# A decoder layer: the softmax denominators of the cross-attention spread by 8 products with 128 weight columns instead of 32 with 32

**Trace summary.** How to read it: one execution, slowest core, us unless ns; L and a number is a source line. 1 busy time by engine, 2 the same in 40 slices (tenths; PEclk the granted TensorE clock), 3 DMA queues, 4 the chain that set the end, 5 groups by cost and what they waited for, 6 DMA issues and landing times.

```text
span 786.4 us, 21767 instructions
## 1 busy us (share of the span) xinstructions
PE 736.3 (94%) x8278; PEld 624.1 (79%) x8278; DVE 564.7 (72%) x2038; ACT 475.9 (61%) x1110; POOL 349.8 (44%) x418
## 2 busy tenths in 40 slices
PE   9899989999999999999997772999999999999996
PEld 7777778888888888888886661888888888888654
DVE  4356478898889888888988885566666666665497
ACT  2666676777777777766775430666666666664133
POOL 0112023434543553356235775455555555565143
PEclk9999999999999999999999995999999999999999
DMA  7422122433443343334211433888888888772996
GB/s 260 143 73 102 63 102 70 135 122 103 148 134 119 109 149 120 125 116 132 94 55 70 136 142 132 258 270 269 259 291 283 267 289 283 247 240 84 403 409 257
DMA packets 69355, 138.84 MB, mean 177 GB/s; under 512 B 10881, under 2 KB 41089, under 8 KB 67202
## 3 DMA queue, kind: packets, MB, share of 16 engines
q1 hardware_dynamic: 52018, 97.97, 38.6%
q0 software_dynamic: 12864, 35.28, 12.0%
q10 hardware_dynamic: 4368, 4.20, 1.5%
HBM read 89.53 MB, written 47.87 MB: 175 GB/s over the span
## 4 chain that ended last, share of the span: by engine, by line
PE 81%; DVE 7%; DMA 5%; issue 2%; POOL 2%; ACT 2%; SPq 1%; ACTq 0%; DVEq 0%
PE banks L611 13%; PE banks L341 11%; PE banks L631 7%; PE banks L414 4%; PE banks L446 4%; PE banks L391 3%; PE banks L437 3%; PE banks L382 3%; PE banks L427 3%; PE banks L523 3%; PE banks L550 3%; PE banks L399 3%; PE banks L563 3%; DMA w_expert_tile<-y 3%; PE banks L515 2%
## 5 line engine op out<-in xcount | busy, mean ns | idle before, releaser
L1452 POOL DMA_INDIRECT y<-yb_tile,idcol_tile x140 | 134.2, 959 | 106.2 <-DVE yb_tile L1291 99.8
L611 PE MATMUL banks<-xbT_tile,wgu_tile 128*128 128x128 f32 x1024 | 136.3, 277 | 0.0
L611 PEld LDWEIGHTS banks<-xbT_tile,wgu_tile 128*128 128x128 f32 x1024 | 125.5, 193 | 0.1
L1291 DVE SCALAR_TENSOR_TENSOR yb_tile<-banks,rowsb_tile 128x256 f32<-128x256 f32 x140 | 67.7, 484 | 80.3 <-PE banks L631 52.1
L968 ACT ACTIVATE wgu_tile<-w_expert_tile 128x512 f32 x128 | 79.8, 623 | 22.3 <-issue 22.2
L1429 POOL DMA_INDIRECT routed<-row_tile,idx_tile x64 | 62.5, 977 | 67.1 <-PE banks L459 51.5
L631 PE MATMUL banks<-w_expert_tile,hb_tile 128*128 x256 | 78.3, 388 | 0.6 <-DVE hb_tile L1278 0.6
L956 ACT ACTIVATE gb_tile<-banks 128x128 f32<-128x128 f32 x140 | 38.8, 277 | 63.7 <-PE banks L611 57.0
L1404 POOL TENSOR_TENSOR rs_tile<-ve_tile,half_neg_tile 128x2 f32<-128x2 f32 x16 | 11.1, 693 | 144.5 <-DVE ve_tile L1080 144.5
L1423 POOL DMA_INDIRECT routed<-row_tile,idx_tile x64 | 61.6, 963 | 28.3 <-issue 18.8
L341 PE MATMUL banks<-const_tile,rowsb_tile 128*128 128x128 f32 x280 | 55.1, 279 | 5.8 <-DMA rowsb_tile<-routed 5.5
(11 more groups left out here) (244 smaller groups left out, 1812.7 us busy)
## 6 DMA issues: line engine op xcount, KB each, us to landing
w_early_tile<-w_expert SPq DMA_DIRECT2D x48, 384.0 KB
rowsb_tile<-routed SPq DMA_DIRECT2D x128, 129.0 KB, 3.3
w_expert_tile<-y SPq DMA_DIRECT2D x15, 1024.0 KB, 14.0
w_expert_tile<-w_expert SPq DMA_DIRECT2D x16, 768.0 KB, 4.6
cT_tile<-ctxT SPq DMA_DIRECT2D x16, 384.0 KB, 3.1
routed<-zrow_tile SPq DMA_DIRECT2D x16, 258.0 KB, 3.6
xT_tile<-xT SPq DMA_DIRECT2D x16, 256.0 KB, 2.9
x_sb_tile<-x SPq DMA_DIRECT2D x16, 256.0 KB, 3.2
```

Of the source, the lines that this page charges most:

```text
L611: m = e.matmul(o[:, h * P:(h + 1) * P], wgu[s % WG][:, k * D + h * EI:k * D + (h + 1) * EI], xbT[s % 2][:, k * P:(k + 1) * P], start=k == ...
L1291: e.scalar_tensor_tensor(yb[s % YS][:, :], bank[6 + s % 2][:, 0:D], rowsb[s % ROWS][:, D:D + 1], rowsb[s % ROWS][:, 0:D], ALU.mult, ALU.ad ...
L1452: e.indirect_dma_start(y, bass.IndirectOffsetOnAxis(ap=idcol[n % ROWS][:, :], axis=0), yb[n % YS][:, :], None).then_inc(SEM[f"st_y{n % YS} ...
```

**Starting point.**

| | before |
|---|---|
| median of three executions | 787.9 us |
| the profiled execution's own time | 788.31 us |
| its span in the profile | 786.4 us |
| TensorE matmuls, busy | 736.3 us (94%), 8278 records |
| TensorE weight loads, busy | 624.1 us (79%), 8278 records |
| VectorE / ScalarE / GpSimd, busy | 564.7 / 475.9 / 349.8 us |
| share of TensorE in the chain that ended last | 81% |

**Reference program.**

```python
scores = jnp.einsum('bnqhd,bnkhd->bnhqk', qh, kh) / np.sqrt(hd)
attn = jax.nn.softmax(scores, axis=-1)
out = jnp.einsum('bnhqk,bnkhd->bnqhd', attn, vh).reshape(b, seq, e)
return out @ out_proj_w.T + out_proj_b
```

**Modification.** For each of the four blocks of 64 tokens and each half of the channels, one product with 128 weight columns replaces four products with 32 columns each, which wrote to 32 rows each of the same bank. The weights, the moving tile and what lands in the bank are the same; so are the waits and the signal at the end. There are 8 products for each sequence instead of 32.

```diff
                     for g in range(DK):
                         at = slice(g * S + t * P + a * CH, g * S + t * P + (a + 1) * CH)
-                        for j in range(4):
-                            dims = (2 * t + a) * D + g * P + 32 * j
-                            m = e.matmul(bank[3][32 * j:32 * j + 32, at], c("spread")[:, dims:dims + 32], rden[:, :],
-                                         start=True, stop=True)
+                        dims = (2 * t + a) * D + g * P
+                        m = e.matmul(bank[3][:, at], c("spread")[:, dims:dims + P], rden[:, :], start=True, stop=True)
             m.then_inc(SEM["p_spread"], 1)
```

**Outcome.** The kernel now needs 0.95% more time.

The kernel after takes 796.27 us (median of ten executions, 793.29 to 798.05) beside 788.04 us of the kernel before in the same rounds. The ratio is 1.0095, with a 95% interval of 1.0077 to 1.0113: slower by about 7.5 us (the two medians lie 8.2 us apart). The granted clock of TensorE was 0.981 of full speed in both profiled executions.

A forecast was written before the change was run, and what follows sets the result against it. The prediction took TensorE, running without a gap in the attention part with the spread on the chain in all 16 sequences, as the bound. It summed 787.9 + 10.6 - 3.5 = 795.0 us, range 791.5 to 799.0.

The forecast's parts named there:

- the step from column groups to whole weights: At the query projection (line 446): costs about 0.15 us now and only moves ahead of the spread.
- The price of a pass: In the spread: 16 passes at the router's 0.101 us, 1.62 us against 0.96; 10.6 us more in all.
- the stalls would go: TensorE's 3.8 us of standstill inside five sequences' spreads goes for the most part, about 3.5 us back.
- late instructions: The reading of TensorE's stalls (3.8 us together, longest 1.64) where hundreds of small matmuls and loads follow each other.
- nothing is lost at VectorE: After the spread: VectorE reads some 0.6 us after its old end, output projection later still; no further loss.
- The way to a time that is not slower: In the spread: passes take half the router's, 16 fit into the old 0.96 us, stalls go; 784 us.

**Why the prediction came near, and which of its steps failed.**

- **The main cause.** A "pass" here is one of the two records of an fp32 product. Eight products with 128 weight columns take longer than 32 with 32 columns because a whole weight load costs 0.111 us and can't be hidden behind 64 moving columns, which need only 0.055 us. The new spread takes 1.93 us in every sequence, of which about 0.15 us is the step from column groups to whole weights that the next matmuls paid before. With half of the moving columns the pass stayed at 0.111 us. With 8 products of 64 weight columns instead of 128, in one column group and with the same moving columns, it fell to 0.058 us. Each of the old products took the time of its 64 moving columns, 0.055 us, and four stood side by side; with all 32 in one column group the spread took 3.55 us instead of 0.90 and the kernel 824.89 us. The Trainium skill, "TensorE: Matmul & The Clock Gate", section "LDWEIGHTS (loading the stationary operand)", puts a load at the number of weight columns divided by 1.2, in ns; for 128 columns that is an estimate of 107 ns. The trace nearly agrees, with 0.111 us for a pass.
- **The price of a pass was taken too low.** This is the step that failed. The prediction read 0.101 us from the 8 passes of the router (the product that picks the experts; whole weights, 32 moving columns, 0.81 us) and expected 16 x 0.101 - 0.96 = 0.66 us more for a sequence, 10.6 us in all. The router's row ends early, and its neighbour's row holds the rest. The group behind it (line 391) takes 1.83 us there, and 1.75 us early in the kernel, where no router stands ahead of it:

```profile
48.09 1.75 PE banks L391 x8
...
95.69 0.81 PE banks L541 x8
96.50 1.83 PE banks L391 x8
```

So (0.81 + 0.08) / 8 = 0.111 us is the router's pass, and by their start times in the trace its passes do follow each other every 111 or 112 ns. In the chain, spread and query projection together took 0.90 + 1.93 = 2.83 us in an undisturbed sequence before and take 1.93 + 1.78 = 3.71 us after: 0.88 us more instead of 0.66, 14.1 us in 16 sequences. Of the 0.22 us between them 0.16 us is the pass; 0.06 us is the old spread, read from a sequence in which it took 0.96 us instead of 0.90.

- **That the stalls would go was right, but they were worth more than forecast.** In the kernel before TensorE stood still in the middle of some spreads with nothing to wait for that the profile shows. The prediction gave back 3.5 of the 3.8 us that it had counted. The idle time inside the spreads went from 4.0 us to nothing. Beside it, products in the same spreads had also come more slowly: the 16 spreads took 20.8 us, where 16 times the undisturbed 0.90 is 14.4, so 6.4 us came back.
- **The two misses cancel.** 14.1 - 6.4 = 7.7 us. The spans of the two profiles differ by 8.1 us and the ratio of 1.0095 gives 7.5 us; the forecast was 7.1. The total was near by luck: the cost was too small by 3.5 us and the gain by 2.9 us.
- **What the stalls are.** They are late instructions, as the prediction read them. All 7 stalls in the spreads of the kernel before come exactly where the 256 instructions of one packet of TensorE's instruction queue end and the next begin, and all end 1.2 to 1.6 us after a packet of this queue has come in. With the spread done twice by small products there were 13, all at such places, and 10.7 us of idle time; with the same spread moved behind 8 long passes 0.5 us was left; with one column group, as many instructions at a quarter of the rate, none. In part their going was chance. A full sequence of the kernel before has 777 records of TensorE, 9 more than three packets, so the border between two packets moved on by only 9 records a time and lay inside 15 of the 16 spreads (in the other 8 the packet was there in time). With 681 records a sequence, and 32 instead of 128 in a spread, it lies in none of the 16. The Trainium skill, "Runtime: NRT & Kernel Launch", section "Instruction fetch mechanics", has the instruction memory refilled in blocks of 16 KiB, or 256 instructions, "mostly hidden". The trace agrees on the size (66 packets with 1.08 MB) and on "mostly", but not for a row of small products: there the longest stall was 1.64 us.
- **That nothing is lost at VectorE was right.** VectorE waits for the spread in all 16 sequences, 9.5 us in all, yet the output projection waits for VectorE only 0.3 us in the whole kernel. With the old spread put behind the query projection this room was used up, and the kernel took 1.0063 times the time of before.
- **The way to a time that is not slower.** The prediction put it as a pass of half the router's cost. That didn't happen with 128 weight columns, but it does with 64: with 16 products of 64 columns in two groups the whole spread took 1.08 us, almost without stalls, and the kernel 0.9929 times the time of before.

**What to carry to other kernels.**

In a row of small matmuls ask three things of each: how many weight columns it loads, how many moving columns it streams, and how many column groups stand side by side. Here a pass cost the larger of the first two (0.055 to 0.058 us for 64, 0.111 us for 128), and column groups shared that cost. A product whose weight columns outnumber its moving columns pays for the load. Wider products still save instructions: the best of the three widths here was 64 weight columns for 64 moving ones, dearer by itself than four groups of 32 but nearly free of stalls. And when fewer instructions are weighed against wider ones, add up the whole row over all its repetitions with its stalls, and read a short group together with its neighbour.

**What the hardware showed that was not expected.**

- Weight loads in different column groups don't take turns in these runs: 32 passes of 64 weight columns in two groups took as long as 16 in one, 1.08 us, though a load of 128 columns holds its pass at 0.111 us.
- A change of the column grouping had a price in these rows. The query projection takes 1.92 to 1.93 us behind column groups of 32 or 64 and 1.78 us behind whole weights; products of 64 columns behind those of 32 cost about 0.14 us more, once for each spread. The Trainium skill, "TensorEngine Tiling (Array Packing)", section "Key Properties", says that changing the tiling mode drains TensorE, and these rows agree.
- Instructions arrive in packets of 256, and in a row of small products TensorE can reach the next packet before it is there: all 22 stalls inside the spreads, in the four kernels that had any, come at such a border between two packets and end 1.2 to 1.6 us after a packet came in.
- The kernel before lost 6.4 us in its 16 spreads this way, in 7 of them by visible idle time, though the page of the profile shows TensorE busy for 8 tenths or more of every slice in which these stalls lie.
